# Finished expert rows scattered by token number, step tables and projection weights moved between stages, in a two-layer graph network

### What does this kernel compute?

```python
def _L0_ffn_ref(x, Wg, bg, W1, b1, W2, b2):
    gate_scores = x @ Wg + bg
    _, idx = jax.lax.top_k(gate_scores, K)               # K = 2
    mask = jax.nn.one_hot(idx, E).sum(axis=-2)
    h = gelu(einsum('td,edh->teh', xf, W1) + b1[None])
    y = einsum('teh,ehd->ted', h, W2) + b2[None]
    return einsum('ted,te->td', y, mf)

def _L1_ffn_ref(h, gate_w, gate_b, w1, b1, w2, b2):
    probs = softmax(x @ gate_w + gate_b)
    idx = argmax(probs); prb = probs[idx]
    pos = cumsum(one_hot)[idx] - 1                       # place within the expert
    kept = pos < C                                       # C = ceil(1.25 * T / E)
    buf = zeros((E, C, D)).at[idx, pos].set(x, mode='drop')
    hmid = relu(einsum('ecd,edf->ecf', buf, w1) + b1)
    ybuf = einsum('ecf,efd->ecd', hmid, w2) + b2
    y_tok = ybuf[idx, minimum(pos, C - 1)] * (prb * kept)
    return nan_to_num(y_tok, nan=0.0, posinf=10000.0, neginf=-10000.0)

x = x + _L0_gnn_ref(layernorm(x), ...) + _L0_mix_ref(...)
x = x + _L0_ffn_ref(layernorm(x), ...)
x = x + _L1_gnn_ref(layernorm(x), ...) + _L1_mix_ref(...)
x = x + _L1_ffn_ref(layernorm(x), ...)
```

### Which lines change?

Rows in the dispatch buffers get wider. In the first layer a slot carries two more numbers, its token number and the number of the token's first expert; in the second it carries the residual row, the probability and the token number (514 numbers for 256). `experts0` works out each slot's destination row and scatters its results to a buffer of two halves, one for first and one for second experts, in token order; `combine_and_project` reads that buffer in plain blocks. `experts1` scales, cleans and adds the residual itself and scatters to the output, where the residual rows have been stored before; `combine_experts1` is gone. The second dispatch buffer is filled with blank slots during `experts0` instead of being zeroed in `edge_steps`. The projection weights are loaded during `edge_steps`, and the step tables are read back during `project_nodes`.

```diff
+RW = 2 * D + 2
+TW = D + 2
...
@@ edge_steps
-                sp.dma_start(m.key_d.rearrange("(j p) e -> p j e", p=P), fd[:, :, :]).then_inc(stored, 16)
+                sp.dma_start(m.key_d.rearrange("(j p) e -> p j e", p=P), fd[:, :, :]).then_inc(m.keyed, 16)
-                sp.wait_ge(stored, 64)
-                sp.dma_start(m.btab, m.btab_d[0:NS].rearrange("(a n) -> a n", a=1)).then_inc(stored, 16)
-                sp.dma_start(m.stab, m.stab_d[0:NS].rearrange("(a n) -> a n", a=1)).then_inc(stored, 16)
-                ends_of_groups = m.need_d[0:NS].rearrange("(g k) -> k g", k=GS)[GS - 1:GS, :]
-                sp.dma_start(m.need, ends_of_groups, allow_slow_non_contiguous=True).then_inc(stored, 16)
-                sp.wait_ge(stored, 112)
...
+                load_projections(act, m, a)
+
+                act.wait_ge(zeroset, 2)
                 n = 0
-                for buf in (m.buf0_d, m.buf1_d):
-                    rows = buf.shape[0] // P
-                    for lo in range(0, rows, ZT):
-                        hi = min(rows, lo + ZT)
-                        act.dma_start(buf[lo * P:hi * P, :].rearrange("(p b) d -> p (b d)", p=P), zeros[:, 0:(hi - lo) * D]).then_inc(zeroed, 16)
-                        n += 16
+                rows = m.buf0_d.shape[0] // P
+                for b0 in range(0, rows, ZT):
+                    b1 = min(rows, b0 + ZT)
+                    act.dma_start(m.buf0_d[b0 * P:b1 * P, :].rearrange("(p b) d -> p (b d)", p=P), zeros[:, 0:(b1 - b0) * TW]).then_inc(zeroed, 16)
+                    n += 16
                 act.wait_ge(zeroed, n)
...
+def load_projections(act, m, a):
+
+    wl, wr, wlt, wrt, bl, br, bcol, attc = m.projections
+    for out, w in ((wl[:, :, 0:D], "L0_gnn_W_l"), (wr[:, :, 0:D], "L0_gnn_W_r"), (wlt[:, :, :], "W_lT"),
+                   (wrt[:, :, :], "W_rT")):
+        act.dma_start(out, a[w].rearrange("(c p) n -> p c n", p=P)).then_inc(m.weighted, 16)
+    for out, w in ((bl[:, 0:D], "L0_gnn_b_l"), (br[:, 0:D], "L0_gnn_b_r")):
+        act.dma_start(out, a[w].partition_broadcast(P)).then_inc(m.weighted, 16)
+    for out, w in ((bcol[:, 0, :], "L0_gnn_b_l"), (bcol[:, 1, :], "L0_gnn_b_r")):
+        act.dma_start(out, a[w].rearrange("(c p) -> p c", p=P), allow_slow_non_contiguous=True).then_inc(m.weighted, 16)
+    act.dma_start(attc[:, :], a["L0_gnn_att"].rearrange("h c -> (h c)").rearrange("(c p) -> p c", p=P), allow_slow_non_contiguous=True).then_inc(m.weighted, 16)
...
@@ project_nodes
+                sp.wait_ge(m.stored, 48)
+                sp.dma_start(m.btab, m.btab_d[0:NS].rearrange("(a n) -> a n", a=1)).then_inc(m.stored, 16)
+                sp.dma_start(m.stab, m.stab_d[0:NS].rearrange("(a n) -> a n", a=1)).then_inc(m.stored, 16)
+                ends_of_groups = m.need_d[0:NS].rearrange("(g k) -> k g", k=GS)[GS - 1:GS, :]
+                sp.dma_start(m.need, ends_of_groups, allow_slow_non_contiguous=True).then_inc(m.stored, 16)
...
+                sp.wait_ge(m.stored, 96)
...
-                dve.wait_ge(s["weights"], 16 * 9)
+                dve.wait_ge(m.weighted, 16 * 9)
+                dve.wait_ge(m.keyed, 16)
...
@@ route
-        disp = sb("disp", [P, 2, 7, D])
+        disp = sb("disp", [P, 2, 7, TW if layer == 0 else RW])
+        first = sb("first", [P, NB])
+        token = sb("token", [P, NB])
...
+                if layer == 1:
+
+                    for g in range(NB // 7):
+                        b0, b1 = 7 * g, min(7 * g + 7, NB - 1)
+                        sp.dma_start(m.out[b0 * P:b1 * P, :].rearrange("(b p) d -> p b d", p=P), res[:, b0:b1, 0:D]).then_inc(s["res_out"], 16)
+                    sp.dma_start(m.out[(NB - 1) * P:N, :], res[0:LAST, NB - 1, 0:D]).then_inc(s["res_out"], 16)
+                    sp.wait_ge(s["res_out"], 16 * (NB // 7 + 1))
...
+                    if v % 7 == 0:
+                        for at, what in ((RW - 2, m.prob), (RW - 1, token)) if layer == 1 else ((TW - 2, token), (TW - 1, first)):
+                            V.tensor_copy(disp[:, v // 7, :, at], what[:, bass.ds(g * 7, 7)]).then_inc(s["t_ready"], 1)
+                    V.tensor_scalar(disp[:, v // 7, v % 7, 0:D], rows_of(k), m.mean[:, bass.ds(k, 1)], m.rstd[:, bass.ds(k, 1)],
                                     ALU.subtract, ALU.mult).then_inc(s["d_ready"], 1)
...
+                    def residual(k, v, r):
+                        if v % 7 == 0 and at_least(k, 14):
+                            act.wait_ge(sent[v // 7], 16 * 7 * r)
+                        nc.scalar.copy(disp[:, v // 7, v % 7, D:2 * D], rows_of(k)).then_inc(s["r_ready"], 1)
+                    pipeline(act, NB, 14, (0, residual))
...
@@ experts0
+                        sp.wait_ge(s["indexed"], j - 1)
                     sp.dma_start(xs[:, u, :], m.buf0_d[bass.ds(j * P, P), :]).then_inc(x_in[u], 16)
 
-                def store(j, u, r):
-                    sp.wait_ge(s["y_ready"], j + 1)
-                    sp.dma_start(m.y0_d[bass.ds(j * P, P), :], y[:, u, :]).then_inc(y_out[u], 16)
-                pipeline(sp, T0, 2, (0, load), (6, store))
-                for u in range(2):
-                    sp.wait_ge(y_out[u], 16 * T0 // 2)
+                pipeline(sp, T0, 2, (0, load))
...
+                def index(j, u, r):
+                    dve.wait_ge(x_in[u], 16 * (r + 1))
+                    V.tensor_scalar(which[:, bass.ds(j, 1)], xs[:, u, TW - 1:TW], m.erow[:, bass.ds(j, 1)], float(NP),
+                                    ALU.not_equal, ALU.mult).then_inc(s["chosen"], 1)
+                    dve.wait_ge(s["chosen"], j + 1)
+                    V.tensor_tensor(idx[:, bass.ds(j, 1)], which[:, bass.ds(j, 1)], xs[:, u, TW - 2:TW - 1], ALU.add).then_inc(s["indexed"], 1)
...
+                pipeline(dve, T0, 2, (0, index), (0, bias1), (1, turned), (2, bias2))
+
+            @block.gpsimd
+            def _(pool):
+                nc.gpsimd.memset(blank[:, :, 0:RW - 1], 0.0).then_inc(s["blank"], 1)
+                nc.gpsimd.memset(blank[:, :, RW - 1:RW], 1.0e6).then_inc(s["blank"], 1)
+                for j in range(T0):
+                    pool.wait_ge(s["indexed"], j + 1)
+                    pool.sem_inc(s["issued"], 1)
+                    pool.wait_ge(s["y_ready"], j + 1)
+                    nc.gpsimd.indirect_dma_start(m.y0_d, bass.IndirectOffsetOnAxis(ap=idx[:, j:j + 1], axis=0), y[:, j % 2, :], None,
+                                                 bounds_check=2 * NP - 1, oob_is_err=False).then_inc(y_out[j % 2], 16)
+                for u in range(2):
+                    pool.wait_ge(y_out[u], 16 * T0 // 2)
 
             @block.scalar
             def _(act):
+                act.wait_ge(s["blank"], 2)
+                slots = m.buf1_d.rearrange("(q p b) d -> q p b d", p=P, b=16)
+                for q in range(NE * CT // 16):
+                    act.dma_start(slots[q], blank[:, :, :].to_broadcast([P, 16, RW])).then_inc(s["blanked"], 16)
+                for e in range(2):
+                    act.dma_start(m.y0_d[e * NP + N:(e + 1) * NP, :], blank[0:NP - N, 0, 0:D]).then_inc(s["blanked"], 16)
...
+                act.wait_ge(s["blanked"], NE * CT + 32)
...
@@ combine_and_project
-                def gather(g, u, r):
-                    if at_least(g, 2):
-                        pool.wait_ge(y_in[u], 16 * G * 2 * r)
-                        pool.wait_ge(s["used"], g - 1)
-                    for e in range(2):
-                        nc.gpsimd.tensor_copy(idx[:, u, e, :], m.back[:, e, bass.ds(g * G, G)]).then_inc(s["indexed"], 1)
-                    pool.wait_ge(s["indexed"], 2 * (g + 1))
-                    pool.sem_inc(s["issued"], 1)
-                    for i in range(G):
-                        for e in range(2):
-                            nc.gpsimd.indirect_dma_start(y[:, u, e, i, :], None, m.y0_d,
-                                                         bass.IndirectOffsetOnAxis(ap=idx[:, u, e, i:i + 1], axis=0))\
-                                .then_inc(y_in[u], 16)
-                pipeline(pool, NGR, 2, (0, gather))
-
             @block.sync
             def _(sp):
                 sp.dma_start(w1[:, :, :], a["L1_gnn_W1"].rearrange("(c p) n -> p c n", p=P)).then_inc(s["weights"], 16)
+
+                rows = m.y0_d.rearrange("(e b p) d -> e p b d", e=2, p=P)
+
+                def load(g, u, r):
+                    if at_least(g, 2):
+                        sp.wait_ge(s["used"], g - 1)
+                    for e in range(2):
+                        sp.dma_start(y[:, u, e, :, :], rows[e][:, bass.ds(g * G, G), :]).then_inc(y_in[u], 16)
...
@@ experts1
+        room = [m.ex[:, i * UT * RW:(i + 1) * UT * RW] for i in range(3)] + [m.big0[:, 4 * KC * F1:4 * KC * F1 + UT * RW]]
+        xs, xt = [one.rearrange("p (t d) -> p t d", d=RW) for one in room], sb("xt", [P, KC, UR])
+                    if at_least(j, 4):
+                        sp.wait_ge(s["finished"], j - 3)
```

(141 more changed lines are left out.)

109 lines of the change are left out of this document (15 added, 94 removed).

### Where does the old version spend its time?

One profiled execution on the slowest core, in us unless ns is written; L12 is line 12 of the kernel. 1 busy time (PEld: TensorE's weight loads), 2 busy tenths in 40 slices (PEclk: granted clock), 3 DMA queues, 4 the chain that ended last, 5 costly groups with the idle time before them and its releaser, 6 DMA issues. The chain is left out here.

```text
span 6778.0 us, 80157 instructions
## 1 busy us (share of the span) xinstructions
PE 4243.8 (63%) x19460; PEld 3426.3 (51%) x19461; DVE 2746.1 (41%) x5930; ACT 733.9 (11%) x1539; POOL 3093.8 (46%) x3149
## 2 busy tenths in 40 slices
PE   3789898888277763499334445554444444748990
PEld 3578787777255543277224334444344444445660
DVE  4233322223899983244333333334333333440006
ACT  0122222222100001122000000000000000011110
POOL 1166666666055532300546666663666666120004
PEclk8787878787599985699655565555555555559995
DMA  6455545454066642222321111111111111012113
GB/s 223 108 166 161 162 155 166 156 162 158 25 192 206 194 135 101 73 64 64 94 59 28 29 28 29 28 29 31 28 29 28 29 28 28 9 44 63 60 56 79
DMA packets 413366, 593.96 MB, mean 88 GB/s; under 512 B 95619, under 2 KB 319907, under 8 KB 411320
## 3 DMA queue, kind: packets, MB, share of 16 engines
q1 hardware_dynamic: 291467, 348.01, 15.4%
q0 software_dynamic: 104768, 200.65, 11.7%
q10 hardware_dynamic: 17052, 44.41, 1.7%
HBM read 390.13 MB, written 207.04 MB: 88 GB/s over the span
## 5 line engine op out<-in xcount | busy, mean ns | idle before, releaser
L1831 POOL DMA_INDIRECT big<-t_d,src_tiles x1564 | 1509.1, 965 | 878.2 <-issue 454.4
L2054 PE MATMUL v_bank<-big,v_oh 128*128 x3328 | 723.3, 395 | 1170.9 <-issue 745.2
L2054 PEld LDWEIGHTS v_bank<-big,v_oh 128*128 128x128 f32 x3328 | 684.4, 305 | 1256.1 <-issue 1255.4
L640 POOL DMA_INDIRECT se_xj<-xl_d,se_idx x832 | 850.7, 1023 | 371.4 <-issue 251.7
L1909 DVE TENSOR_TENSOR big<-big,v_bank 128x64 f32 x1664 | 367.3, 221 | 1363.6 <-DMA se_xj<-xl_d,se_idx 1018.0
L737 PE MATMUL se_z_ps<-big,se_oht 128*128 x1664 | 582.1, 481 | 74.9 <-issue 59.7
L683 DVE TENSOR_TENSOR se_z<-se_z_ps,se_xj 128x528 f32<-128x528 f32 x416 | 290.5, 706 | 589.0 <-PE se_z_ps L737 284.9
L1011 PE MATMUL ae_bank<-ae_v,ae_oh 128*128 128x266 f32 x1664 | 419.0, 407 | 167.5 <-DVE big L995 132.6
L759 PEld LDWEIGHTS se_al_ps<-atta,se_zt 128*128 128x128 f32 x3328 | 492.9, 227 | 34.4 <-issue 34.3
L759 PE MATMUL se_al_ps<-atta,se_zt 128*128 128x8 f32 x3328 | 476.4, 270 | 28.6 <-DVE ex L692 22.5
L966 POOL TENSOR_TENSOR ae_v<-ae_v,ex 128x1536 f32<-128x1536 f32 x104 | 297.4, 2860 | 421.2 <-DMA ae_v<-xj_d 421.2
(11 more groups left out here) (398 smaller groups left out, 5803.1 us busy)
## 6 DMA issues: line engine op xcount, KB each, us to landing
xj_d<-se_xj SPq DMA_DIRECT2D x208, 528.0 KB
ae_v<-xj_d SPq DMA_DIRECT2D x208, 528.0 KB
big<-t_d,src_tiles POOLq DMA_INDIRECT x1564
buf_d<-ex ACTq DMA_DIRECT2D x10, 2048.0 KB
e_xs<-buf_d SPq DMA_DIRECT2D x106, 128.0 KB
y_d<-e_y SPq DMA_DIRECT2D x106, 128.0 KB
se_xj<-xl_d,se_idx POOLq DMA_INDIRECT x832
v_xt<-xnt_d SPq DMA_DIRECT2D x98, 128.0 KB
```

The lines of the kernel that those rows point to most:

```text
L640: nc.gpsimd.indirect_dma_start(half_of(u)[:, k, :], None, table, bass.IndirectOffsetOnAxis(ap=idx[:, u, k:k + 1], axis=0)).then_inc(landed ...
L1831: nc.gpsimd.indirect_dma_start(rows[:, t % RING, :], None, table, bass.IndirectOffsetOnAxis(ap=m.srct[:, t:t + 1], axis=0)).then_inc(lande ...
L2054: last = nc.tensor.matmul(bank[u][:, k * MH:(k + 1) * MH], oh[:, u, k, :], of_block(rows, at[k]), start=True, stop=True)
```

### How long did it take before?

| what | value |
|---|---|
| median of 3 runs | 6780.61 us (6774.49 to 6781.9) |
| the profiled execution: its own time, its span | 6779.68 us, 6778.0 us |
| TensorE matmul (PE), busy | 4243.8 us, 63% |
| VectorE (DVE), busy | 2746.1 us, 41% |
| GpSimd (POOL), busy | 3093.8 us, 46% |
| ScalarE (ACT), busy | 733.9 us, 11% |
| DMA moved | 593.96 MB, mean 88 GB/s |

### Did it help?

The kernel now needs 6.5% more time.

The changed kernel takes 7212.28 us (median of 10 runs, 7177.99 to 7236.1) against 6777.55 us for the kernel before, measured beside it (median of 10 runs). The ratio is 1.0652, with a 95% interval of 1.0624 to 1.0679: the change makes the kernel 6.5% slower.

The account below looks back on a forecast made before the run. Stages end in barriers, so a shorter stage should shorten the span by as much; -25 - 13 + 22 - 150 + 18 + 4 = -144 us, hence 6637 us, range 6600 to 6675.

Parts of the forecast that it names:

- these operations and the scatter together: First expert layer: two small VectorE operations and a GpSimd scatter per tile were put at 6 us added.
- The way to the other side that was named: First expert layer: tiles wait for scattered writes to land, 4.3 to 5.9 us per tile, 170 us more, 6807 us; slower 0.02.
- The four fills before ScalarE's first copy: First expert layer: ScalarE issues four large fills before its first copy, adding 16 us; four x loads took 14.16 us.
- The saving in the first combination: First combination: VectorE already sets the gathers' pace, so plain loads save only the first filling, about 13 us.
- The second expert layer: Its last unit gets a tail of 18 us: 8.6 us chain over four blocks, then four scatters landing, about 9 us.
- the start: Before the projections: about 25 us of VectorE's 32.04 us idle go, with one buffer zeroed and weights loaded behind x.
- the last combination: End of the kernel: the last combination with its barrier, about 150 us from 6629 to 6778 us, goes.
- The second routing, with its wider rows: Second routing: its wider rows may cost 4 us.

### Why was the prediction wrong?

**The main cause.** The changed kernel is slower, 7212.28 us for 6777.55, because each load of a tile into the first expert layer was made to wait for an index operation that stands behind the previous tiles' work on VectorE. The forecast had put these operations and the scatter together at 6 us, without a working, and expected 6637 us in all. The layer went from 448.0 to 1162.7 us. Moving only the index operations two tiles earlier in VectorE's order took it to 501.7 us and the kernel to 0.967 of the one before, instead of 1.065; adding only these operations and their wait to the old kernel took the layer to 1076.1 us, 628 of the 715 us by which the change lengthened it, and the kernel from 6705.5 to 7326.5 us (one run).

**The step that failed: two small operations per tile were costed without the wait that they bring.** They last 0.20 and 0.16 us, and VectorE has room: it was busy 194 of 1000 us in the middle of the stage. But the input tiles have two buffers, and the load of tile j+2 may overwrite tile j only when its index has been read out. On VectorE that reading stood behind the copy and the biases of earlier tiles, which wait for the turn that TensorE began with tile j+1 to end; and TensorE's next turn begins with the transposes of tile j+2, for which it needs the load. The prefetch of two tiles had become none. A turn is then TensorE's work, VectorE's copy and second bias, the two index operations and a full load, one behind the other: 10.55 us on average for 4.10. With the index operations earlier in the order a turn took 4.10 us again, so there they cost nothing; of the scatter 10 us were left, at the end of the stage.

**Why the loss is larger than the waits.** TensorE stood 423 us waiting for loads. Its own busy time rose as well, from 438.7 to 656.5 us in the stage, for the same instructions. Every turn has an idle stretch of about 4 us, and after it TensorE runs for a while at the lower clock: in the turn from 3302.89 us the four matmuls behind the transposes took 3.39 us at a granted clock of 0.55, and the rest of the turn ran at 1.00. With no pause before them, in the kernel before, the same four took 1.88 us. The mean of 0.81 over the stage's middle counts the idle time too, so it lies above the clock that the busy time met. The whole loss is named by this: 422 us more waiting for loads, 218 of busy time, 42 by which the first tile started later, 24 of idle time before the matmuls behind the transposes and 10 at the end of the stage make 716 us, beside the 715 measured.

The load's share can be read too: SyncE issued a load at 3310.59 us and the transposes began at 3312.85, 2.3 us later; a turn earlier it was 2.0 us (3300.87 to 3302.89). The Trainium skill's page "DMA: Bandwidth & Descriptors", in its section "Anatomy of one DMA — SWDGE (gpsimd) path", puts the fixed cost of a transfer that GpSimd issues at about 2.0 us. These loads of 129 KB took about that long in all, but SyncE issued them; no run here shows the page's figure for a load that GpSimd issues.

**The way to the other side that was named** was a buffer of finished rows held until its scattered write had landed. It was the right stage and the wrong loop, and its 5.9 us per tile had no row behind it. With a plain store in place of the scatter the kernel took 7142.8 us beside 6705.5 for the one before, a ratio of 1.065 and so no faster; and with the index moved the stage ran at full pace with all scatters in it.

**The four fills before ScalarE's first copy were under-sized**, at 16 us: issuing them took 30.59 us and the two small ones behind them, which the forecast left out, 13.67 us. The mechanism was right. The forecast took the price from four loads of x that were issued in 14.16 us, but those are 1536 KB each and the fills 4112 KB. With the index moved, and the fills issued in the first routing instead, the layer fell by another 44.5 us, from 501.7 to 457.2.

**The saving in the first combination was under-sized**, at 13 us: the stage fell by 67.0 us, from 209.9 to 142.9. The forecast took a wait of GpSimd for VectorE to mean that VectorE sets the pace. Followed one step further, VectorE was itself idle. Its waits in that stage of the kernel before (who waited for whom, us in total, times, longest):

```profile
DVE big L1727 <- DMA fa_xs<-in_x: 60.9, 14, 8.2
DVE big L1727 <- PE cp_bank L1766: 31.6, 30, 3.1
DVE cp_y L1691 <- DMA cp_y<-y_d,cp_idx: 23.2, 1, 23.2
```

With plain loads the first kind is gone and the second is 40.1 us. Which transfer it was is not settled: the name in the row belongs to an earlier stage, and the pauses held TensorE and ScalarE as well. That they went with the gathers is shown, not how the gathers brought them: the change does nothing else in that stage, and it took 141 to 143 us in the three variants of the changed kernel that were run, with plain loads, and 207 us in the old kernel with the index operations added, which still gathers.

**The second expert layer** was given a tail of 18 us and no gain. The tail is there (22 us), yet the stage is 27.5 us shorter. TensorE's matmuls of the second product there, before and after:

```profile
L2314 PE MATMUL e_bank<-big,e_ht 128*128 128x256 f32 x1024 | 240.8, 398 | 32.6 <-DVE e_y L2266 31.9 <-ACT e_ht L2279 0.7
```

```profile
L2403 PE MATMUL e_bank<-big,e_ht 128*128 128x256 f32 x1024 | 225.2, 381 | 0.7 <-issue 0.7
```

Before, TensorE waited 31.9 us for VectorE to add the second bias, whose result had a single buffer; the change gives it two, and that wait is gone. The matmuls also went from 398 to 381 ns. That the second buffer did it is read from the code and these rows; no run changed the buffer alone.

**What held:** the start (27 us earlier for VectorE's first projection work, 25 forecast) and the last combination (150 us gone, as forecast). The second routing, with its wider rows, cost 0.5 us (160.0 for 159.4) of the 4 allowed. Outside the first expert layer the change saved 269 us where 166 were forecast; the first combination and the second expert layer make about 100 of the difference.

### What carries over to other kernels?

A small operation that reads a tile is also a new owner of the tile's buffer. Before costing it by its duration, ask where it stands in its engine's order, what that engine waits for ahead of it, and whether the load that it now releases is wanted by that very engine chain; two buffers prefetch only if the release comes early. And where a row says that one engine waits for another, look at what the other waits for before calling it the pace.

### What did the runs show of the hardware?

Short pauses cost TensorE twice: with idle stretches of about 4 us in each turn of 10.55 us, the same matmuls took 1003 ns on average for 597, and in one turn the first four after the pause ran at a granted clock of 0.55, those behind them at 1.00. A scatter of 128 rows of 1 KB that GpSimd issued in 0.98 us, one per tile, ran beside a TensorE that was busy 319 of 320 us; the last one delayed the end of the stage by 10 us. And large fills made their issuing engine stand: four, of 4112 KB each, together held ScalarE's queue for 30.59 us, and two of 22 KB behind them for 13.67 us more.
